# Attention: the maximum's three parts on 96 rows, and another order of SyncE's transfers

**Trace summary.** One profiled execution on the slowest core, in us unless ns is written; L12 is line 12 of the kernel. 1 busy time (PEld: TensorE's weight loads), 2 busy tenths in 40 slices (PEclk: granted clock), 3 DMA queues, 4 the chain that ended last, 5 costly groups with the idle time before them and its releaser, 6 DMA issues. The chain is left out here.

```text
span 1925.4 us, 31795 instructions
## 1 busy us (share of the span) xinstructions
PE 1470.6 (76%) x11904; PEld 617.3 (32%) x11904; DVE 1320.9 (69%) x1900; ACT 1116.2 (58%) x1538; POOL 418.4 (22%) x473
## 2 busy tenths in 40 slices
PE   2478888888588948388888887347888888858894
PEld 2212222222557944112222222221222222255794
DVE  6898888883572237888888882789888888356222
ACT  6347777778233424267777776534777777823342
POOL 3500000000165535300000000250000000016554
PEclk9868998989589978688899899577899988958997
DMA  7512222211012732412122211051222221001275
GB/s 203 200 65 59 62 62 62 61 46 22 16 54 92 219 114 79 159 50 60 60 60 61 59 42 33 7 201 62 61 62 60 62 60 46 21 18 52 90 214 166
DMA packets 105995, 153.20 MB, mean 80 GB/s; under 512 B 27099, under 2 KB 75115, under 8 KB 104994
## 3 DMA queue, kind: packets, MB, share of 16 engines
q1 hardware_dynamic: 100866, 142.91, 24.7%
q0 software_dynamic: 4992, 8.45, 1.3%
HBM read 99.78 MB, written 52.15 MB: 79 GB/s over the span
## 5 line engine op out<-in xcount | busy, mean ns | idle before, releaser
L942 DVE TENSOR_REDUCE maxes<-f_att_ring 128x2 f32<-128x1024 f32 x512 | 606.8, 1220 | 85.7 <-PE f_att_ring L848 76.8
L990 ACT ACTIVATE f_att_probs<-f_att_ring 128x1024 f32<-128x1024 f32 x512 | 515.9, 1027 | 177.7 <-PE f_att_ring L873 170.5
L894 PE MATMUL f_att_ps_o<-f_att_probs,v 128*9 128x256 f32 x4096 | 334.9, 401 | 3.5 <-ACT f_att_probs L990 3.4
L942 DVE TENSOR_REDUCE maxes<-a_att_ring 128x2 f32<-128x1024 f32 x256 | 303.6, 1220 | 44.9 <-PE a_att_ring L848 40.3
L990 ACT ACTIVATE a_att_probs<-a_att_ring 128x1024 f32<-128x1024 f32 x256 | 258.1, 1026 | 90.5 <-PE a_att_ring L873 86.8
L873 PE MATMUL f_att_ring<-q_stack,k_stack 51*128 51x512 bf16 x1024 | 211.9, 410 | 78.8 <-DMA q_stack<-f_att_m_part 55.7
L848 PE MATMUL f_att_ring<-k_stack,q_stack 48*128 48x512 bf16 x1024 | 219.6, 426 | 65.4 <-PEq L1487 28.6
L894 PE MATMUL a_att_ps_o<-a_att_probs,v 128*9 128x256 f32 x2048 | 168.1, 403 | 1.6 <-ACT a_att_probs L990 1.6
L873 PEld LDWEIGHTS f_att_ring<-q_stack,k_stack 51*128 51x128 bf16 x1024 | 49.7, 94 | 311.0 <-DVE maxes L942 134.3
L1297 ACT ACTIVATE f_moe_hidden<-f_moe_psh,f_moe_weights 128x256 f32<-128x256 f32 x184 | 76.8, 470 | 122.0 <-PE f_moe_psh L1244 118.7
L873 PE MATMUL a_att_ring<-q_stack,k_stack 51*128 51x512 bf16 x512 | 105.9, 410 | 41.3 <-DMA q_stack<-a_att_m_part 31.0
(11 more groups left out here) (180 smaller groups left out, 1696.0 us busy)
## 6 DMA issues: line engine op xcount, KB each, us to landing
f_moe_weights<-in_mlp SPq DMA_DIRECT2D x46, 578.0 KB, 4.4
q_stack<-q_dram SPq DMA_DIRECT2D x96, 96.0 KB
k_stack<-k_dram SPq DMA_DIRECT2D x96, 96.0 KB
v<-v_dram SPq DMA_DIRECT2D x24, 288.0 KB, 3.0
q_dram<-f_proj_part SPq DMA_DIRECT2D x16, 384.0 KB, 2.8
k_dram<-f_proj_part SPq DMA_DIRECT2D x16, 384.0 KB, 2.6
q_stack<-q_dram SPq DMA_DIRECT2D x96, 64.0 KB
k_stack<-k_dram SPq DMA_DIRECT2D x96, 64.0 KB
```

The source lines that it names most:

```text
L894: last = pe.matmul(ps_o[32 * g:32 * g + VW, j % 2, q], v_sb[b % 2][:, kt, 4 * j + g, :], probs[:, (8 * j + 2 * kt + g // 2) % PROBS, g % 2 ...
L942: dve.tensor_reduce(by_pair[:, half, :, c], ring_slot("queries", r * UNITS + w), AX.X, ALU.max).then_inc(q_maxed, 1)
L990: act.activation(probs[:, v % PROBS], ring_slot("keys", b * UNITS + v), ACT.Exp, scale=SCALE).then_inc(exp_done, 1)
```

**Starting point.**

| what | value |
|---|---|
| median of 3 runs | 1931.08 us (1926.67 to 1932.68) |
| the profiled execution | 1927.6 us, span 1925.4 us |
| busy: TensorE, VectorE, ScalarE, GpSimd | 1470.6, 1320.9, 1116.2, 418.4 us |
| 16 maxima in a row, undisturbed | 19.32 us |
| two inversions of denominators in a row start at | 272.10 and 318.54 us |
| 12 loads of half a stack, issued from and to | 280.80 to 288.15 us |
| share of the DMA engines busy, 306-308, 308-310, 310-312, 312-314 us | 0.46, 0.44, 0.32, 0.11 |
| granted clock, 274-276, 276-278, 278-280, 280-282, 282-284, 284-286 us | 1.00, 0.63, 0.50, 0.50, 0.66, 1.00 |
| in layers 1 and 3, TensorE's key tiles waited for the maximum's rows | 55.7 us |

**Computes.**

```python
q = q.reshape(b, s, h, dh); k = k.reshape(b, s, h, dh); v = v.reshape(b, s, h, dh)
scores = jnp.einsum('bqhd,bkhd->bhqk', q, k) / jnp.sqrt(jnp.float32(dh))
attn = jax.nn.softmax(scores, axis=-1)
ctx = jnp.einsum('bhqk,bkhd->bqhd', attn, v).reshape(b, s, d)
x = x + ctx @ Wo + bo
...
x = x + 0.5 * ffn(layernorm(x)); x = x + attn(layernorm(x)); x = x + 0.5 * ffn(layernorm(x))
```

**Modification.** The maxima of half a batch are first written three times side by side by GpSimd (96 columns), so that one transpose gives 96 rows, one for each part of each row. Two marks per row then let the same instructions yield the first part, the second or the third on their own rows, and two transfers of 48 rows take the place of six. The semaphores count accordingly. GpSimd waits for the stores of the stage before at its start. VectorE inverts after unit 12 in place of unit 4. SyncE moves the maximum's second half before it loads stored outputs back (which it did at the end of the round before, right after the store), and spreads the inverted denominators after the loads of the next stack's first half.

```diff
@@ Core, load_weights
+        self.part_marks = sb("part_marks", [P, 2])
...
+        (k.part_marks[:], a["part_marks"]),
...
-            for i in range(PARTS):
-                for m in range(2):
-                    at = m * ROW_TILE + MAX_ROW + i
-                    sp.dma_start(k.q_stack[b % 2][at:at + 1, half * PAIRS // 2:(half + 1) * PAIRS // 2, :],
-                                 m_part[m * HM // 2:(m + 1) * HM // 2, half, i, :]
-                                 ).then_inc(m_loaded[half], 16)
+            for m in range(2):
+                at = m * ROW_TILE + MAX_ROW
+                sp.dma_start(k.q_stack[b % 2][at:at + PARTS, half * PAIRS // 2:(half + 1) * PAIRS // 2, :],
+                             m_part[m * MR // 2:(m + 1) * MR // 2, half, :]).then_inc(m_loaded[half], 16)
...
@@ -761,11 +764,10 @@
                 rows = slice(32 * g, 32 * g + VW)
                 sp.dma_start(k.o_dram[rows, :], o_sb[rows].rearrange("p j t -> p (j t)")
                              ).then_inc(o_stored, 16)
+
+        def regroup(sp, count):
+
             sp.wait_ge(o_stored, 16 * 4 * count)
-
-        def regroup(sp, count):
-
-            store_outputs(sp, count)
             for j in range(GROUPS):
                 sp.dma_start(den[32 * j:32 * j + 32, :],
                              o_rows[j, :, DH, :].rearrange("g (c t) -> g c t", c=DH)
@@ -791,19 +793,21 @@
             for r in range(BATCH + 1):
                 if r >= 1:
                     load_max(sp, r - 1, 1)
+                if r >= 2:
+                    regroup(sp, r - 1)
                 if 1 <= r < BATCH:
                     sp.wait_ge(v_loaded, 16 * r)
                     if r >= 2:
                         sp.wait_ge(pv_done, BLOCKS // 2 * (r - 1))
                     load_v(k, sp, r, r % 2, v_loaded)
-                if r >= 2:
-                    spread(sp, r - 1)
                 if r < BATCH - 1:
                     if r >= 1:
                         sp.wait_ge(k_scored, UNITS * (r - 1) + UNITS // 2)
                     else:
                         sp.wait_ge(loaded[0], 16 * STACK_LOADS)
                     load_stack(sp, r + 1, 0)
+                if r >= 2:
+                    spread(sp, r - 1)
                 if r < BATCH:
                     load_max(sp, r, 0)
                 if r < BATCH - 1:
@@ -813,9 +817,10 @@
                         sp.wait_ge(loaded[1], 16 * STACK_LOADS)
                     load_stack(sp, r + 1, 1)
                 if 1 <= r < BATCH:
-                    regroup(sp, r)
+                    store_outputs(sp, r)
 
             store_outputs(sp, BATCH)
+            sp.wait_ge(o_stored, 16 * 4 * BATCH)
             sp.wait_ge(o_free, BATCH)
             for j in range(GROUPS):
                 heads = slice(32 * j, 32 * j + 32)
-                pe.wait_ge(q_maxed, UNITS * b + UNITS // 2 * (half + 1))
+                pe.wait_ge(m_repeated, 2 * b + half + 1)
                 moved = GROUPS * (b - 1) + 2 if half == 0 else GROUPS * b
                 if moved > 0:
                     pe.wait_ge(o_moved, moved)
-                pe.transpose(ps_o[0:HM, 1, 0:P], maxes[:, half * HM:(half + 1) * HM],
-                             k.ident[:]).then_inc(m_turned, 1)
+                pe.transpose(ps_o[0:MR, 1, 0:P], m_thrice[:], k.ident[:]).then_inc(m_turned, 1)
...
-                    if r >= 2 and w == 4:
+                    if r >= 2 and w == 12:
...
-                act.mul(m_row[:], ps_o[0:HM, 1, 0:P], -1.0).then_inc(m_first, 1)
-                if b >= 1:
-                    act.wait_ge(m_loaded[half], 16 * 2 * PARTS * b)
-                act.wait_ge(m_first, idx + 1)
-                act.mul(m_part[:, half, 0, :], ps_o[0:HM, 1, 0:P], -1.0).then_inc(m_moved, 1)
+                act.mul(m_row[:], ps_o[0:MR, 1, 0:P], -1.0)
+                act.activation(m_high[:, 0], ps_o[0:MR, 1, 0:P], ACT.Identity,
+                               scale=k.part_marks[0:MR, 0:1]).then_inc(m_moved, 1)
...
+                pool.wait_ge(q_maxed, UNITS * b + UNITS // 2 * (half + 1))
+                pool.tensor_copy(m_thrice[:].rearrange("p (m i c) -> p m i c", m=2, i=PARTS),
+                                 maxes[:, half * HM:(half + 1) * HM].rearrange("p (m c) -> p m c", m=2).unsqueeze(
+                                     2).to_broadcast([P, 2, PARTS, HM // 2])).then_inc(m_repeated, 1)
                 pool.wait_ge(m_moved, idx + 1)
-                pool.tensor_tensor(m_rest[:], m_row[:], m_part[:, half, 0, :],
-                                   ALU.subtract).then_inc(m_less, 1)
-                pool.tensor_tensor(m_part[:, half, 1, :], m_row[:], m_part[:, half, 0, :],
-                                   ALU.subtract).then_inc(m_second, 1)
+                pool.tensor_tensor(m_rest[:], m_row[:], m_high[:, 0], ALU.subtract).then_inc(m_less, 1)
                 pool.wait_ge(m_less, idx + 1)
+                pool.tensor_scalar(m_high[:, 1], m_rest[:], k.part_marks[0:MR, 1:2], None,
+                                   ALU.mult).then_inc(m_second, 1)
                 pool.wait_ge(m_second, idx + 1)
-                pool.tensor_tensor(m_part[:, half, 2, :], m_rest[:], m_part[:, half, 1, :],
+                if b >= 1:
+                    pool.wait_ge(m_loaded[half], 16 * 2 * b)
+                pool.tensor_tensor(m_part[:, half], m_rest[:], m_high[:, 1],
                                    ALU.subtract).then_inc(m_split, 1)
...
+            for sem_, value in stores:
+                pool.wait_ge(sem_, value)
...
+    part = np.arange(P)[:, None] % (PARTS * PAIRS * TPB // 2) // (PAIRS * TPB // 2)
...
+        "part_marks": (part > np.arange(2)).astype(f) * np.array([-1, 1], f),
```

More of the change, by code:

```diff
@@ L159, in _ @@
             dve.wait_ge(zeroed, 2)
-WEIGHT_LOADS = 15
+WEIGHT_LOADS = 16
 def by_member(ap):
@@ L683, in attend @@
     HM = MAXES // 2
+    MR = PARTS * HM
     HQ = SEQ // 2
@@ L717, in attend @@
         maxes = k.maxes
-        m_row = sb("m_row", [HM, P])
-        m_rest = sb("m_rest", [HM, P])
-        m_part = sb("m_part", [HM, 2, PARTS, P], BF16)
+        m_thrice = sb("m_thrice", [P, MR])
+        m_row = sb("m_row", [MR, P])
+        m_rest = sb("m_rest", [MR, P])
+        m_high = sb("m_high", [MR, 2, P], BF16)
+        m_part = sb("m_part", [MR, 2, P], BF16)
         *loaded, v_loaded = loads
@@ L723, in attend @@
         q_scored, q_maxed = map(sem, ("q_scored", "q_maxed"))
-        m_turned, m_moved, m_first, m_less, m_second, m_split = map(sem, (
-            "m_turned", "m_moved", "m_first", "m_less", "m_second", "m_split"))
+        m_repeated, m_turned, m_moved, m_less, m_second, m_split = map(sem, (
+            "m_repeated", "m_turned", "m_moved", "m_less", "m_second", "m_split"))
         m_loaded = [sem("m_loaded0"), sem("m_loaded1")]
@@ L865, in score_keys @@
                 if v == 0:
-                    pe.wait_ge(m_loaded[0], 16 * 2 * PARTS * (b + 1))
+                    pe.wait_ge(m_loaded[0], 16 * 2 * (b + 1))
                 if v == UNITS // 2:
-                    pe.wait_ge(m_loaded[1], 16 * 2 * PARTS * (b + 1))
+                    pe.wait_ge(m_loaded[1], 16 * 2 * (b + 1))
                 await_ring("keys", b * UNITS + v)
```

**Effect.** The edit cost 1.6% of the run time.

The changed kernel takes 1959.79 us (median of 4 runs, 1958.15 to 1964.2) against 1929.68 us of the kernel before on the same chip: ratio 1.016, 95% interval [1.0135, 1.0185], about 30 us slower. The profiled span grew from 1925.4 to 1956.2 us.

A forecast was written before the change was run, and what follows sets the result against it. VectorE's 32 maxima per batch were taken to set attention's pace until TensorE is held up. Per layer 12 - 2.5 - 4.5 = 5 us lost, three layers 15 us; forecast 1943 us, between 1909 and 1966.

The forecast's parts named there:

- Both old holds vanish: Attention, from the third batch: VectorE's 2.62 us wait for denominators and 3.26 us wait for the maximum's rows both go.
- the last round: Attention's last round saves ScalarE's 3.56 us wait and about 1 us of slow clock: 4.5 us per layer.
- A new hold of VectorE's: TensorE's transpose at unit 17 waits for GpSimd's copy behind the division, 28.4 against 21.1 us: 7.3 us.
- the landing of the reciprocals' store behind the stack loads: SyncE's stack loads end about 18.3 us after a batch's first maximum; the reciprocal's store was put at 23.2.
- The other terms: After the reciprocal's store: spread load to division 3.4 us, division 1.27 us, GpSimd's copy 0.5 us (estimate).
- A full round: Five batches per layer lose 9.7 us each, 2.4 us more than before; 12 us per layer in the sum.
- round 7: The seventh round loads no stack and gains 2.5 us per layer.
- the sum: Net loss per layer 12 - 2.5 - 4.5 = 5 us, 15 us over three layers.
- The way to the other side: Reciprocal's store lands in 2.1 us, not delayed; five batches cost nothing more, kernel about 1910 us; faster given 0.22.
- the form of the maximum: Follow-ups' rival, no chance given: 96 rows, longer GpSimd split, additional copy and slower clock after holds cost the time.

**Why the prediction named the right chain and was too low.**

The main cause is the one forecast. SyncE sends the inverted denominators behind twelve stack loads, so they land late; GpSimd's division waits for them; the copy that TensorE's transpose needs stands behind the division, and TensorE, which feeds VectorE, stands still. In the trace TensorE's matmul unit waited 108.6 us for that copy in layers 1 and 3 and 55.4 us in layer 2. With only GpSimd's two steps swapped, so that it divides last, the kernel took 1820.42 us instead of 1959.79 us, and the kernel before took 1928.09 us. So the rest of the change is a gain of some 108 us, and this one wait turned it into a loss.

The forecast was 1943 us, 12 to 13 us slower; measured were 30 us. Point by point, where a batch's round has 32 units with one maximum of VectorE's each, counted from 0:

- **Both old holds vanish: right.** In the kernel before, VectorE waited 2.62 us for the denominators, and 3.26 us later in the round for TensorE, which waited for the maximum's rows. Both are gone from these rounds. In the last round the forecast gain was 4.5 us per layer; the first layer shows 4.9 us.
- **A new hold of VectorE's, as TensorE's transpose at unit 17 waits for the copy: right in kind and place, too short.** The forecast was 7.3 us; the trace shows 10.41 to 12.08 us in the five full rounds of the first layer, for instance 10.41 us before 303.59 us.
- **The step that failed is one term, the landing of the reciprocals' store behind the stack loads.** It was put at 4.9 us (18.3 to 23.2). The row that it leaned on, the outputs' store behind such loads, gives 5.5 us from that store's last issue, and no reason stands for the 0.6 us less. Counted from the end of the stack loads, which is what the term needed, the same store in the kernel before took 7.7 us (306.73 to 314.44 us), and 7.7 to 8.7 us in all six such rounds of the first layer, against 5.7 us in the round without stack loads (444.88 to 450.54 us). The reciprocals' store took 7.28 us in the batch shown and 7.3 us as a median of 21. With the spread put back ahead of the stack loads it took 1.5 us, which shows the cause. The other terms held: 3.4 us from the spread load to the division (297.21 to 300.61), 1.26 us for the division, 0.27 us for the copy (forecast 0.5). Counted from the batch's first maximum (271.00 us) the stack loads ended at 18.9 us instead of 18.3. That is 0.6 us late at the start, 2.4 us in the landing and 0.2 us less in the copy: 2.8 of the 3.1 us by which this hold was too short.
- **What that is worth.** A full round was to cost 2.4 us more than before; rounds 3 to 6 of the first layer cost 18.80/4 = 4.7 us more. In the whole first layer the full rounds lost 21.2 us (forecast 12), round 7, which loads no stack, gained 4.9 us (forecast 2.5), and the last round gained 4.9 us (forecast 4.5). That leaves 11.4 us against the 5 us of the sum. The three layers together lost 31 us against 15. The hold, 10.9 us in the mean of these five rounds, was 3.6 us longer than forecast, but a round lost only 2.3 us more, and the last two rounds gained more than forecast. That these smaller errors ran against the large one was luck. The sum's 15 us on 1931.08 us would also have given 1946 us; the forecast of 1943 us lies 3 us below it, and no reason stands for that.
- **The way to the other side did not come.** It was that the store lands in 2.1 us in spite of the stack loads. It lands in 7.3.

Was it the form of the maximum? No. The kernel before with only SyncE's new order and the later inversion, still with 32 rows and six transfers, took 1978.3 us in one execution, with holds of 11 us at unit 24, where the split behind the division makes the rows late. With the three-fold rows, and the copy alone moved ahead of the division, it was 1911.81 us and the hold 7 us. For the whole gain both things of the first half, the copy and the split, have to come ahead of the division.

The Trainium skill says on the page "DMA: Bandwidth & Descriptors", in "Queues, rings and completion order", that on each DMA engine the descriptors of one issuing engine's ring are consumed in ring order. The traces agree: 32 KB landed 7.3 us after their issue behind stack loads and 1.5 us without them.

**What to carry to other kernels.**

An engine that only does side work (here GpSimd dividing an older batch) becomes part of the pacing path as soon as a step that the pacing engine waits for stands behind a long wait in its program. Before putting a new step there, look at what the engine waits for just ahead of it, and put the urgent step first: here that swap was worth 139 us. A small transfer costs what its queue still holds: count its landing from the end of the large loads ahead (here about 7 us, against 1.5 us with none ahead), and keep round trips through DRAM and urgent rows ahead of them. Putting the round trip back ahead of the loads, and nothing else, was worth 82 us here (1959.79 to 1877.85 us).

**What the runs showed of the hardware.**

- Twelve stack loads, issued in 7.4 us, kept the queue behind them busy for about 7 us more: reciprocals of 32 KB landed 7.3 us after issue, against 1.5 us with no such loads ahead, and TensorE had the maximum's rows, two transfers of 12 KB, 7.25 us after their first issue, against 3.03 us. The stretches below show the tail. The last stack load was issued at 289.59 us, and from 290 to 298 us about 450 KB still moved (rate times 2 us, added up), of which the reciprocals are 32 KB. From 292 to 296 us the DMA share is only 0.12 to 0.13, as much as two of the 16 DMA engines busy all the time. Why so few carried the rest is open; no run changed the form of the stack loads.
- A longer hold did not cost a longer time at the slow clock. Granted clock and busy times in stretches of the changed kernel around the hold (us of the stretch, busy time of TensorE, its weight loads, VectorE, ScalarE and GpSimd, granted clock, DMA share, GB/s):

```profile
290.00:292.00 2.00, 2.00 (x24) 0.65 (x24) 2.00 (x3) 1.58 (x3) 0.00 (x0) 1.00 0.38 115
292.00:294.00 2.00, 0.46 (x8) 0.00 (x0) 1.18 (x1) 0.65 (x1) 0.00 (x0) 1.00 0.12 49
294.00:296.00 2.00, 0.00 (x0) 0.00 (x0) 0.00 (x0) 0.00 (x0) 0.00 (x0) 1.00 0.13 53
296.00:298.00 2.00, 0.00 (x0) 0.00 (x0) 0.00 (x0) 0.00 (x0) 0.00 (x0) 0.79 0.03 10
298.00:300.00 2.00, 0.00 (x0) 0.00 (x0) 0.00 (x0) 0.00 (x0) 0.00 (x0) 0.50 0.43 131
...
304.00:306.00 2.00, 2.00 (x20) 0.26 (x12) 1.28 (x2) 1.08 (x2) 0.77 (x2) 0.50 0.00 0
306.00:308.00 2.00, 2.00 (x22) 0.34 (x14) 1.29 (x2) 1.56 (x3) 0.00 (x0) 0.65 0.06 12
308.00:310.00 2.00, 1.97 (x24) 0.52 (x23) 1.97 (x3) 1.66 (x3) 0.00 (x0) 1.00 0.00 0
```

  TensorE had stood idle since about 292.5 us; the clock is at the lower of its levels (0.50, 1.2 GHz) by 298 us, and back at 1.00 (2.4 GHz) by 308 us, less than 6 us after work resumed at 302.1. In the kernel before, TensorE resumed at 278.2 us after an idle time of 3.22 us, with the clock at 0.50, and the clock was back at 1.00 by 284 us, again less than 6 us later. In the microsecond in which it rose it averaged 0.80 (307 to 308 us) and before 0.82 (283 to 284 us), so the two rises came about 5.3 and 5.2 us after work resumed. The slow part after the hold of the changed kernel was therefore no larger, though the hold was three times as long.
- On GpSimd the widened split costs little more for three times the rows: 0.42 us for a subtraction of 96x128 as for 32x128; the multiplication by a mark per row took 0.60 us.
